# A four-stage graph network kernel: a stage's closing work moved into the next stage, weights and row constants ahead

## The chip, the cores and the metric
One core of a Trainium2 chip runs the whole network in one launch. The metric is the device time of the launch in microseconds. Before the change it is 2981.02 us, the median of three runs (2980.5 to 2981.21). Engines are named as in the profile: PE is TensorE, DVE VectorE, ACT ScalarE, POOL GpSimd, SP the queue that issues all DMAs here.

## The reference
Four residual blocks on `x` of 64 graphs x 128 nodes x 384 features, with an adjacency of 128 x 128 per graph. After each block the sum is normalised:

```python
x = _layernorm(x + _L0_gnn_ref(x, adj, ...), axis=-1)    # gat, 2 layers
x = _layernorm(x + _L1_gnn_ref(x, adj, ...), axis=-1)    # digcn, 2 layers
x = _layernorm(x + _L2_gnn_ref(x, adj, ...), axis=-1)    # attention, 12 heads, adj is a bias
x = _layernorm(x + _L3_gnn_ref(x, adj, ...), axis=-1)    # digcn, 1 layer
```

A gat layer scores with two projections, masks with the adjacency, weights a third projection, normalises the rows (deviation plus 0.001, gain, shift) and takes the positive part. A digcn layer takes a softmax of `h h^T / sqrt(384)`, masks it, and sums a left, a self and a right projection by the upper part, the diagonal and the lower part; then the same kind of normalisation and positive part. The attention block has four 384 x 384 projections and no inner normalisation. (Both digcn stages work on transposed scores, and read the transposed adjacency `adj_t` that gat stores.)

## The kernel before
The four blocks are four stages, `gat_phase`, `digcn_phase` with two layers, `mha_phase`, and `digcn_phase` with one layer. Each is one program block: every engine has its own instruction list, written by hand, and they meet at the block's end, where `Memory.clear` frees the stage's semaphores and all engines pass a barrier (L31). No engine begins the next stage's work before that; only weights and the first graphs are loaded ahead.

Within a stage, 16 iterations each take four graphs as two pairs, p = 0 and 1. A visit is one layer of one pair, so an iteration has n = 2 visits per layer: 4 in gat and the first digcn, 2 in the attention and the last digcn. `halves` (L113) runs the first iteration, a hardware loop of 14, and the last iteration, and then each engine's own `last()`. A visit's opening (transposes, high and low parts of `h`) is issued in the visit before, and its closing in the visit after: PE never waits for a normalisation within a stage.

f32 products are made of three products of rounded operands, `split_product` (L150): high x high, low x high, high x low. A weight of 384 x 384 is loaded into a slot of `raw`, rounded by ACT into `w_hi` (L989 in digcn, L1585 in the attention), and DVE makes the low part `w_lo` (L1137, L1802). This happens at the head of each stage, and for a second layer's three weights at the end of the first visit. The `raw` slots of the next stage are loaded by SP early in a stage.

What closes a pair: DVE's `bn_stats` and `bn_aggr` on the context `cn`, a root on POOL (L351, L921), the normalised `tn`, two affine passes with gain and shift of 768 elements a row (POOL inside a stage, L939 and L945; DVE itself at a stage's end, L616 and L619 in gat), the residual with the positive part (L623, L1229), the second statistics (L559, L1234), another root (L367, L957), the output (DVE L575 in gat, ACT L1069 in digcn, ACT L1625 in the attention) and the store by SP. At a stage's end `last()` does all of this for the last pairs, with the engines one behind the other. Row constants (biases, gains, shifts) are loaded by SP at the head of each stage.

## Time and profile before

| what | us |
|---|---|
| median of 3 runs | 2981.02 |
| profiled execution | 2980.3 |
| its span | 2978.5 |
| PE busy | 2873.7 (96%) |
| DVE busy | 2396.4 (80%) |
| ACT busy | 1932.1 (65%) |
| POOL busy | 1459.4 (49%) |
| PE idle ahead of the second, third and fourth stage | 16.46, 16.91, 5.54 |

The profile is one execution. Busy time excludes waiting; the times of rows count from the span's start. In a row of a timeline stand the start, the duration, the engine, the line, the operation, what it writes and reads, how many are merged, and in brackets the engine's idle time before it with what ended that. TensorE's matmuls overlap their neighbours, so a row's duration is not what it adds. The clock of a stretch is the mean of what the throttle granted, as a share of full.

### The profile page before, as it was taken

The numbers are of one execution on the slowest core, as the hardware profiler recorded it, in microseconds if no ns is written. First come the engines' busy times: TensorE is split into PE (matmuls) and PEld (weight loads), VectorE is DVE, ScalarE is ACT, GpSimd is POOL, SyncE is SP. The second block draws the span as 40 slices with busy tenths as digits, with TensorE's granted clock in tenths as the row PEclk, the third lists the DMA queues.
The fourth block names the chain that finished last, engine by engine and source line by source line (L and its number), as shares of the span: only waits on it lengthen the run. The fifth ranks groups of instructions, "written<-read, shape, count | busy, mean of one in ns | idle before, by whom it ended". The sixth has DMA issues, their size and how long they took to land. (4 is left out here: it accounts for less than half of the span.)

```text
span 2978.5 us, 67543 instructions
## 1 busy us (share of the span) xinstructions
PE 2873.7 (96%) x21632; PEld 2775.5 (93%) x21632; DVE 2396.4 (80%) x5894; ACT 1932.1 (65%) x4979; POOL 1459.4 (49%) x1442
## 2 busy tenths in 40 slices
PE   8999999999997999999999996999999997999997
PEld 7999999999996999999999996899898996999997
DVE  5887887887887888887887886778778786899998
ACT  4444444444444676676676674888888886777776
POOL 1323323323322554554554553555656554777776
PEclk9999999999998999999999998999999998999998
DMA  4011010110112011011011010111111111121211
GB/s 140 29 45 39 28 55 30 33 50 30 42 41 78 28 37 35 26 37 35 26 38 35 26 42 30 58 48 49 37 49 49 37 49 50 54 74 62 74 62 57
DMA packets 124269, 137.39 MB, mean 46 GB/s; under 512 B 8112, under 2 KB 124080, under 8 KB 124208
## 3 DMA queue, kind: packets, MB, share of 16 engines
q1 hardware_dynamic: 124208, 136.62, 14.7%
q8 instruction: 33, 0.54, 0.1%
q14 instruction: 28, 0.23, 0.0%
HBM read 82.06 MB, written 54.53 MB: 46 GB/s over the span
## 5 line engine op out<-in xcount | busy, mean ns | idle before, releaser
L150 PE MATMUL g_pj<-g_w_hi,g_h_hi 128*128 128x384 f32 x2112 | 732.6, 347 | 1.6 <-DVE g_v_lo L1166 0.9
L150 PE MATMUL g_pj<-g_w_hi,g_h_lo 128*128 128x384 f32 x2112 | 712.4, 337 | 0.0
L150 PE MATMUL g_pj<-g_w_lo,g_h_hi 128*128 128x384 f32 x2112 | 484.3, 337 | 0.0
L150 PEld LDWEIGHTS g_pj<-g_w_hi,g_h_hi 128*128 128x128 f32 x2112 | 397.8, 188 | 3.8 <-DVE g_v_lo L1166 1.5
L150 PEld LDWEIGHTS g_pj<-g_w_hi,g_h_lo 128*128 128x128 f32 x2112 | 398.1, 188 | 0.0
L150 PEld LDWEIGHTS g_pj<-g_w_lo,g_h_hi 128*128 128x128 f32 x2112 | 379.1, 188 | 0.0
L953 POOL TENSOR_TENSOR g_own<-g_vself,g_bself 128x384 f32<-128x384 f32 x192 | 193.2, 1012 | 230.5 <-ACT g_bself L1020 162.2
L1613 ACT ACTIVATE mh_e_s<-mh_a_s,mh_nb 128x128 f32<-128x128 f32 x768 | 297.1, 393 | 1.5 <-DVE mh_nb L1703 1.5
L150 PE MATMUL g_pj<-g_h_hi,g_w_hi 128*128 128x256 f32 x1152 | 288.6, 280 | 1.8 <-ACT g_h_hi L407 1.8
L150 PE MATMUL g_pj<-g_h_hi,g_w_lo 128*128 128x256 f32 x1152 | 288.4, 280 | 0.0
L1014 ACT ACTIVATE g_v_hi<-g_pj 128x384 fp32r<-128x384 f32 x384 | 184.4, 485 | 114.6 <-PE g_pj L150 113.8
L1538 POOL TENSOR_TENSOR mh_e_s<-mh_e_s,mh_rd 128x512 f32<-128x512 f32 x192 | 194.6, 1042 | 114.6 <-DVE mh_rd L1720 114.6
L1166 DVE TENSOR_TENSOR g_v_lo<-g_pj,g_v_hi 128x384 fp32r<-128x384 f32 x384 | 205.8, 548 | 24.7 <-ACT g_v_hi L1014 21.9
L351 POOL TENSOR_TENSOR g_sd<-g_vs,half_c 128x2 f32<-128x2 f32 x64 | 44.6, 697 | 361.4 <-DVE g_vs L543 361.4
L420 ACT ACTIVATE g_g_hi<-g_pj 128x512 fp32r<-128x512 f32 x192 | 114.2, 595 | 163.3 <-PE g_pj L150 163.3
L150 PEld LDWEIGHTS g_pj<-g_h_hi,g_w_hi 128*128 128x128 f32 x1152 | 216.9, 188 | 2.2 <-ACT g_h_hi L407 2.2
L150 PEld LDWEIGHTS g_pj<-g_h_hi,g_w_lo 128*128 128x128 f32 x1152 | 217.0, 188 | 0.0
L150 PE MATMUL g_pj<-g_h_lo,g_w_hi 128*128 128x256 f32 x1152 | 203.9, 285 | 0.0
L1544 POOL TENSOR_TENSOR mh_a_half<-mh_a_s 128x768 f32<-128x768 f32 x64 | 117.8, 1841 | 125.6 <-DVE mh_a_s L1697 125.6
L150 PEld LDWEIGHTS g_pj<-g_h_lo,g_w_hi 128*128 128x128 f32 x1152 | 162.7, 188 | 6.7 <-DVE g_h_lo L488 2.9
L514 DVE TENSOR_TENSOR g_g_lo<-g_pj,g_g_hi 128x512 fp32r<-128x512 f32 x192 | 132.2, 688 | 44.8 <-ACT g_g_hi L420 44.8
L939 POOL TENSOR_TENSOR g_t<-g_tn,g_g_row 128x768 f32<-128x768 f32 x62 | 114.9, 1853 | 106.4 <-ACT g_tn L1053 106.4
(191 smaller groups left out, 8194.4 us busy)
## 6 DMA issues: line engine op xcount, KB each, us to landing
x<-o SPq DMA_DIRECT2D x96, 384.0 KB, 2.8
xin<-x SPq DMA_DIRECT2D x96, 384.0 KB, 3.5
xin<-in_x SPq DMA_DIRECT2D x32, 384.0 KB, 3.5
out_x<-o SPq DMA_DIRECT2D x32, 384.0 KB, 2.8
adjin<-in_adj SPq DMA_DIRECT2D x64, 128.0 KB, 3.1
adjin<-adj_t SPq DMA_DIRECT2D x64, 128.0 KB, 3.2
adj_t<-g_adj_t SPq DMA_DIRECT2D x32, 128.0 KB, 1.9
raw<-in_L_gnn_W_left SPq DMA_DIRECT2D x3, 576.0 KB, 4.6
```

What stands on the lines that cost most here:

```text
L150: last = pe.matmul(out, a, b, start=(first and i == 0), stop=(close and i == len(products) - 1))
L351: pool.tensor_tensor(sd[:], vs[:], half_c[:], ALU.pow).then_inc(sd_ready, 1)
L420: i = act.activation(g_hi[:, j], pj[:, j % RING, :].rearrange("p (w b s) -> p w b s", w=2, b=GB), ACT.Copy)
L514: i = dve.tensor_tensor(g_lo[:, j].rearrange("p w b s -> p (w b s)"), pj[:, j % RING, :], g_hi[:, j].bitcast(F32).rearrange("p w b s -> p ...
L939: pool.tensor_tensor(t2[:], tn[:], g_row[:].unsqueeze(1).broadcast_to([P, GB, H]), ALU.mult).then_inc(t2_ready, 1)
L953: pool.tensor_tensor(own[:, b], vself[:, b], bself[:, b], ALU.add).then_inc(own_ready, 1)
L1014: act.activation(v_hi[:, j // 2, j % 2, 0:H], pj[:, j % RING, 0:H], ACT.Copy).then_inc(hi_ready, 1)
L1166: dve.tensor_tensor(v_lo[:, j // 2, j % 2, 0:H], pj[:, j % RING, 0:H], v_hi[:, j // 2, j % 2, 0:H].bitcast(F32), ALU.subtract).then_inc(lo ...
L1538: pool.tensor_tensor(e_s[b][:, heads], e_s[b][:, heads], rd[b][:, heads].unsqueeze(2).broadcast_to([P, HJ, S]), ALU.mult).then_inc(p_ready, 1)
L1544: pool.tensor_tensor(a_half[b][:], a_s[b][:, :, 0:S // 2], a_s[b][:, :, S // 2:S], ALU.add).then_inc(half_ready, 1)
L1613: act.activation(e_s[b][:, h], a_s[b][:, h], ACT.Exp, bias=nb[b][:, h:h + 1], accum_out=esum[b][:, h:h + 1]).then_inc(e_ready, 1)
```

## The change
Three things move.

1. Closing work. gat's `last()` stops behind ACT's `cn`, digcn's behind the sum `dd`, the attention's behind the second pair's `add_x`. A new class `Tail` does the rest in the next stage: in digcn's and the attention's first visit for both pairs of the stage before (for the attention's last pair, in the last digcn, only the second statistics, root, output and store). The affine passes are POOL's there. What is handed over (`cn`, `tn`, `t2`, `t3`, `y`, `xres`, `dd`) lies in tiles of `Shared`. SP stores the moved outputs ahead of the second iteration's loads.
2. Weights. `w_hi` and `w_lo` are shared, six slots. In the last iteration ACT rounds, and DVE splits, weights of the next stage: in gat's and digcn's visits k = 2 and 3 three roundings and two low parts; in the attention's last iteration three roundings and two low parts. The third low part (and the attention's third and fourth) are made in the next stage's first visit.
3. Row constants. `Constants` holds each stage's rows in tiles of its own; gat's SP queue loads those of all later stages behind its loads of the second iteration, 19 DMAs. gat's own are 6 DMAs in place of 5.

In the attention's `last()` the order changes besides: ACT's exponentials of the second graph go ahead of most of the copies, POOL normalises the second graph ahead of the root, and PE transposes the second graph ahead of the first graph's output projection. The attention's buffers `at`, `o_hi` and `o_lo` lie in shared tiles. Line numbers shift, so a row of the change has another number for the same work.

```diff
+        self.w_hi = ctx.enter_context(nc.sbuf_tensor("w_hi", [P, self.SLOTS, KC, H], F32R))
+        self.w_lo = ctx.enter_context(nc.sbuf_tensor("w_lo", [P, self.SLOTS, KC, H], F32R))
+        self.work = sb("work", [4, GB, H])
+        self.cn, self.tn, self.t2, self.t3 = (self.work[:, k] for k in range(4))
+        self.y = [sb(f"y{p}", [GB, H]) for p in range(2)]
+        self.xres = [sb(f"xres{p}", [GB, H]) for p in range(2)]
+        self.dd = sb("dd", [GB])
...
+    def round_weight(self, act, g):
+        w, count, slot = self.jobs[g]
+        act.wait_ge(self.loaded[w], 16 * count)
+        act.activation(self.w_hi[:, slot], self.raw[:, w], ACT.Copy).then_inc(self.w_hi_done, 1)
+    def low_weight(self, dve, g):
+        w, count, slot = self.jobs[g]
+        dve.wait_ge(self.w_hi_done, g + 1)
+        dve.tensor_tensor(self.w_lo[:, slot], self.raw[:, w], self.w_hi[:, slot].bitcast(F32),
+                          ALU.subtract).then_inc(self.w_ready, 1)
...
+class Tail:
...
+    def affine(self, pool):
+        s = self.s
+        pool.wait_ge(self.tn_ready, 1)
+        pool.tensor_tensor(s.t2[:], s.tn[:], self.gain.unsqueeze(1).broadcast_to([P, GB, H]), ALU.mult).then_inc(self.t2_ready, 1)
+        pool.wait_ge(self.t2_ready, 1)
+        pool.tensor_tensor(s.t3[:], s.t2[:], self.shift.unsqueeze(1).broadcast_to([P, GB, H]), ALU.add).then_inc(self.t3_ready, 1)
+    def residual(self, dve):
+        dve.wait_ge(self.t3_ready, 1)
+        dve.scalar_tensor_tensor(self.s.y[1][:], self.s.t3[:], 0.0, self.s.xres[1][:], ALU.max, ALU.add).then_inc(self.y_ready, 1)
+    def store(self, sp, p):
+        at = (2 * (NIT - 1) + p) * GB
+        sp.wait_ge(self.o_ready[p], 1)
+        sp.dma_start(self.out[bass.ds(at, GB)].rearrange("b s h -> s b h"), self.s.o[p][:]).then_inc(self.s.stored[p], 16)
...
+class Constants:
...
+    def load(self, sp):
+        for tile, sources in zip((self.row, self.col), self.sources):
+            for i, a in enumerate(sources):
+                sp.dma_start(tile[:, i], a).then_inc(self.loaded, 16)
...
@@ gat_phase @@
+            for c in later_consts:
+                c.load(sp)
             sp.wait_ge(w_ready, NW)
             shared.load(sp, next_weights)
...
+            def split_weights_ahead(k):
+                for w in (NW, NW + 1) if k == n - 2 else (NW + 2,):
+                    shared.round_weight(act, w)
...
+                if final(it) and k > 1:
+                    split_weights_ahead(k)
...
+                if final(it) and k > 1:
+                    split_weights((NW + k - n + 2,))
             def last():
                 close_sums(n * NIT - 1)
                 add_bias(L - 1, n * NIT - 1)
-                close_stats(n * NIT - 1)
-                close_norm(n * NIT - 1)
-
-                g = 2 * NIT - 1
-                dve.wait_ge(tn_ready, n * NIT)
-                dve.tensor_tensor(t2[:], tn[:], a_row[:].unsqueeze(1).broadcast_to([P, GB, H]), ALU.mult).then_inc(t2_ready, 1)
-                dve.wait_ge(t2_ready, g + 1)
-                dve.wait_ge(t4_ready, g)
-                dve.tensor_tensor(t3[:], t2[:], b_row[:].unsqueeze(1).broadcast_to([P, GB, H]), ALU.add).then_inc(t3_ready, 1)
-                dve.wait_ge(t3_ready, g + 1)
-                dve.wait_ge(xin_free[1], NIT)
-                dve.wait_ge(y_ready, g)
-                dve.scalar_tensor_tensor(y[1][:], t3[:], 0.0, xres[1][:], ALU.max, ALU.add).then_inc(y_ready, 1)
...
@@ digcn_phase @@
+            for p in tail_pairs:
+                tail.store(sp, p)
             for p in range(2):
                 load_x(1, p)
                 load_adj(1, p)
-            sp.wait_ge(w_ready, NW)
+            sp.wait_ge(w_ready, w_first + NW)
             shared.load(sp, next_weights)
+            for p in range(2):
...
+                if first(v) and tail.kind != "mha":
+                    tail.affine(pool)
+                    tail.out_norm(pool, 1)
...
+            if tail.kind != "mha":
+                tail.deviation(pool)
+            for p in tail_pairs[:1]:
+                tail.out_norm(pool, p)
+            pool.wait_ge(consts.loaded, consts.total)
...
+                if first(v) and tail.kind != "mha":
+                    tail.normalise(dve)
                 if l:
                     row_max(it, l, p, v)
                 if has_prev:
                     out_stats(it - 1, k)
                     out_variance(it - 1, k)
                 take_lo(1, v)
+                if first(v):
+                    shared.low_weight(dve, w_first + 2)
                 take_attention(v)
+                if first(v):
+                    tail.output(dve, tail_pairs[0])
                 take_lo(2, v)
                 take_lo(3, v)
+                if first(v) and tail.kind != "mha":
+                    tail.residual(dve)
+                    tail.out_variance(dve, 1)
                 if first(it) and k % 2 == 0 and l < L - 1:
                     split_weights(l + 1)
+                if final(it) and k > 1 and next_weights:
+                    shared.low_weight(dve, w_first + NW + k - n + 2)
                 if has_next:
                     open_visit(nl, np_, v + 1)
                 if done:
                     out_shift(it - 1, k)
+                if first(v) and tail.kind != "mha":
+                    tail.output(dve, 1)
                 if has_prev and pl == L - 1:
                     residual(pi, pp)
             def last():
                 row_sums(n * NIT - 1)
                 add_bias(L - 1, n * NIT - 1)
                 add_own(n * NIT - 1)
                 close_stats(n * NIT - 1)
                 close_sums(1, n * NIT - 1)
+                if next_adj is None:
+                    finish()
...
+            if tail.kind != "mha":
+                tail.variance(dve)
+            tail.out_variance(dve, tail_pairs[0])
             open_visit(0, 0, 0)
-            split_weights(0)
-            dve.wait_ge(c_loaded, 16 * CONSTS)
+            dve.wait_ge(consts.loaded, consts.total)
...
@@ mha_phase @@
+            tail.deviation(pool)
+            tail.out_norm(pool, 0)
+            tail.affine(pool)
+            tail.out_norm(pool, 1)
...
+                if final(it) and k == 0:
+                    shared.round_weight(act, w_first + 4)
             def last():
                 v = n * NIT - 1
                 exps(0, 1, v)
-                take_e(0, (0, 1, 2), v)
                 exps(1, 1, v)
+                take_e(0, (0,), v)
                 exps(2, 1, v)
+                take_e(0, (1, 2), v)
+                shared.round_weight(act, w_first + 5)
                 out_variance(0, v - 1)
                 take_o(0, 0, v)
                 take_e(1, (0, 1, 2), v)
+                take_o(1, 0, v)
                 output(NIT - 1, 0)
-                take_o(1, 0, v)
-                out_variance(1, v)
-                output(NIT - 1, 1)
+                shared.round_weight(act, w_first + 6)
             for b in range(GB):
                 open_visit(b, 0, 0)
-            split_weights(0, 1, 2, 3)
+            shared.round_weight(act, w_first + 3)
...
+                if final(it) and k == 0:
+                    shared.low_weight(dve, w_first + 4)
             def last():
                 v = n * NIT - 1
                 sums(0, v)
+                find_pads(1, v)
                 out_stats(1, 0, v - 1)
-                find_pads(1, v)
                 sums(1, v)
+                shared.low_weight(dve, w_first + 5)
+                take_o(0, 0, v)
                 out_shift(NIT - 1, 0)
-                take_o(0, 0, v)
                 add_x(NIT - 1, 0, 1, 0, v)
-                out_stats(0, 1, v)
                 take_o(1, 0, v)
                 add_x(NIT - 1, 1, 1, 0, v)
-                out_stats(1, 1, v)
-                out_shift(NIT - 1, 1)
-
+            tail.variance(dve)
             for b in range(GB):
                 open_visit(b, 0, 0)
-            for w in range(4):
-                dve.wait_ge(w_hi_done, w + 1)
-                dve.tensor_tensor(w_lo[:, w], raw[:, w], w_hi[:, w].bitcast(F32), ALU.subtract).then_inc(w_ready, 1)
-            dve.wait_ge(c_loaded, 16 * 2)
+            tail.out_variance(dve, 0)
+            tail.normalise(dve)
+            shared.low_weight(dve, w_first + 2)
+            tail.output(dve, 0)
+            shared.low_weight(dve, w_first + 3)
+            tail.residual(dve)
+            tail.out_variance(dve, 1)
+            tail.output(dve, 1)
+            dve.wait_ge(consts.loaded, consts.total)
...
                 attend(0, 1, 0, v, False)
-                project_out(0, 0, v, False)
                 transpose_attention(1, 0, v, False)
                 transpose_attention(1, 1, v, False)
                 transpose_attention(1, 2, v, False)
+                project_out(0, 0, v, False)
...
@@ build @@
+        gat_phase(nc, a["x"], a["adj"], c0, (c1, c2, c3), shared, w0, w1, adj_t, x1, adj_t)
+        digcn_phase(nc, x1, adj_t, 2, c1, ("gat", c0.row[:, 2], c0.row[:, 3]), 6, range(6), shared, w2, a["adj"], x2)
+        mha_phase(nc, x2, a["adj"], c2, ("digcn", c1.row[:, 6], c1.row[:, 7]), 12, (4, 0, 1), shared, w3, adj_t, x3)
+        digcn_phase(nc, x3, adj_t, 1, c3, ("mha", None, None), 16, (4, 0, 1), shared, [], None, a["out"])
```

How the instructions stand on three engines, before and in the change:

DVE in digcn's first visit, from the take of the second projection (`g_v_lo`) on, before (L1137 is the second layer's split, L1143 the second visit's opening):
```order
L1166 TENSOR_TENSOR g_v_lo<-g_pj,g_v_hi 128x384
L1171 TENSOR_TENSOR g_a_lo<-g_au,g_a_hi 128x512
L1166 TENSOR_TENSOR g_v_lo<-g_pj,g_v_hi 128x384 x2
L1137 TENSOR_TENSOR g_w_lo<-raw,g_w_hi 128x1152 x3
L1143 TENSOR_TENSOR g_h_lo<-g_tp,g_h_hi 128x3x128 x2
L1191 COPY g_rs<-g_cx 128x4
```

and in the change, from the first such take behind the diagonal sums to the second visit's opening (L102 is the split of a weight, L195, L173, L179, L183 and L185 are the tail's output, residual and statistics):
```order
L1272 TENSOR_TENSOR g_v_lo<-g_pj,g_v_hi 128x384
L102 TENSOR_TENSOR w_lo<-raw,w_hi 128x1152
L1277 TENSOR_TENSOR g_a_lo<-g_au,g_a_hi 128x512
L195 TENSOR_SCALAR o<-y,g_last_ymv,g_last_yr 128x384 x2
L1272 TENSOR_TENSOR g_v_lo<-g_pj,g_v_hi 128x384 x2
L173 SCALAR_TENSOR_TENSOR y<-work,xres 128x768
L179 BN_STATS g_last_ystats<-y 128x6 x2
L183 BN_AGGR g_last_ymv<-g_last_ystats 128x2 x2
L185 TENSOR_SCALAR g_last_yv<-g_last_ymv 128x2
L102 TENSOR_TENSOR w_lo<-raw,w_hi 128x1152 x3
L1249 TENSOR_TENSOR g_h_lo<-g_tp,g_h_hi 128x3x128 x2
L195 TENSOR_SCALAR o<-y,g_last_ymv,g_last_yr 128x384 x2
```

A low part, an output, a residual, a set of statistics and another output came between the takes and the opening of the second visit.

DVE at the head of the attention, before, from the opening halves (L1684) over the four low parts (L1802) to the first scores:
```order
L1684 TENSOR_TENSOR mh_h_lo<-mh_rb,mh_h_hi 128x3x128 x2
L1802 TENSOR_TENSOR mh_w_lo<-raw,mh_w_hi 128x1152 x4
L1689 TENSOR_TENSOR mh_v_s<-mh_rb,mh_bv_row 128x384
L1697 SCALAR_TENSOR_TENSOR mh_a_s<-mh_sc,adjin 128x3x128 x4
L1684 TENSOR_TENSOR mh_h_lo<-mh_rb,mh_h_hi 128x3x128
```

and in the change, behind the opening halves and the first pair's statistics (L160 is the tail's normalisation, L1815 and L1823 are `take_v` and `scale_scores`):
```order
L160 TENSOR_SCALAR work<-work,mh_last_mv,mh_last_rr 128x384 x2
L102 TENSOR_TENSOR w_lo<-raw,w_hi 128x1152
L195 TENSOR_SCALAR o<-y,mh_last_ymv,mh_last_yr 128x384 x2
L102 TENSOR_TENSOR w_lo<-raw,w_hi 128x1152
L173 SCALAR_TENSOR_TENSOR y<-work,xres 128x768
L179 BN_STATS mh_last_ystats<-y 128x6 x2
L183 BN_AGGR mh_last_ymv<-mh_last_ystats 128x2 x2
L185 TENSOR_SCALAR mh_last_yv<-mh_last_ymv 128x2
L195 TENSOR_SCALAR o<-y,mh_last_ymv,mh_last_yr 128x384 x2
L1815 TENSOR_TENSOR mh_v_s<-mh_rb,c_row 128x384
L1823 SCALAR_TENSOR_TENSOR mh_a_s<-mh_sc,adjin 128x3x128 x4
```

Two of four low parts left the place, and the closing of two pairs came in ahead of `take_v`.

ACT in the attention's `last()`, before (L1613 exponentials, L1601 copies of transposed attention, L1606 rounding, L1625 output):
```order
L1613 ACTIVATE mh_e_s,mh_esum<-mh_a_s,mh_nb 128x128 x16
L1601 ACTIVATE mh_at<-mh_sc 128x512 x3
L1613 ACTIVATE mh_e_s,mh_esum<-mh_a_s,mh_nb 128x128 x8
L1619 ACTIVATE mh_yv<-mh_ymv 128x2
L1606 ACTIVATE mh_o_hi<-mh_ra 128x384
L1601 ACTIVATE mh_at<-mh_sc 128x512 x3
L1625 ACTIVATE o<-mh_y,mh_ynm,mh_yr 128x384 x2
L1606 ACTIVATE mh_o_hi<-mh_ra 128x384
```

and in the change (L1735, L1723, L1728 and L1747 are the same; L96 rounds a weight):
```order
L1735 ACTIVATE mh_e_s,mh_esum<-mh_a_s,mh_nb 128x128 x20
L1723 ACTIVATE work<-mh_sc 128x512
L1735 ACTIVATE mh_e_s,mh_esum<-mh_a_s,mh_nb 128x128 x4
L1723 ACTIVATE work<-mh_sc 128x512 x2
L96 ACTIVATE w_hi<-raw 128x1152
L1741 ACTIVATE mh_yv<-mh_ymv 128x2
L1728 ACTIVATE w_hi<-mh_ra 128x384
L1723 ACTIVATE work<-mh_sc 128x512 x3
L1728 ACTIVATE w_hi<-mh_ra 128x384
L1747 ACTIVATE o<-y,mh_ynm,mh_yr 128x384 x2
L96 ACTIVATE w_hi<-raw 128x1152
```

Of the eight exponentials behind the three copies four now stand ahead of them all and four behind the first; the second pair's variance and output left, and two roundings came.

## Rows read from the trace of the kernel before
**Rows 1.** Stretches: length, busy PE, PEld, DVE, ACT, POOL, clock, DMA share, GB/s
```profile
1000.00:1100.00 100.00, 99.40 (x615) 97.81 (x614) 79.92 (x218) 68.94 (x156) 50.91 (x55) 1.00 0.09 28
...
900.00:950.00 50.00, 31.52 (x174) 30.03 (x173) 35.49 (x85) 24.67 (x49) 11.71 (x18) 0.76 0.20 58
1800.00:1850.00 50.00, 24.60 (x163) 22.87 (x162) 27.90 (x62) 18.62 (x34) 10.56 (x12) 0.76 0.07 24
2500.00:2550.00 50.00, 39.13 (x243) 36.52 (x236) 25.61 (x64) 29.19 (x72) 19.16 (x24) 0.81 0.16 47
```

**Rows 2.** Timeline, gat's end: start, duration, engine, line, operation, idle before and releaser
```profile
886.83 0.69 DVE L514 TENSOR_TENSOR g_g_lo<-g_pj,g_g_hi 128x512 fp32r<-128x512 f32 x1 [0.81 <-ACT g_g_hi L420]
...
901.28 1.05 ACT L433 ACTIVATE g_cn<-g_cx,g_rden 128x384 f32<-128x384 f32 x2 [2.51 <-DVE g_cx L531]
...
907.62 0.96 DVE L623 SCALAR_TENSOR_TENSOR g_y<-g_t,g_xres 128x768 f32<-128x768 f32 x1
...
911.70 1.01 DVE L559 BATCH_NORM_STATS2 g_ystats<-g_y 128x6 f32<-128x384 f32 x2
...
914.11 0.87 DVE L575 TENSOR_SCALAR o<-g_y,g_ymv,g_yr 128x384 f32<-128x384 f32 x2 [0.81 <-POOL g_yr L367]
...
916.67 1.51 PE L1323 MATMUL g_tp<-ident,xin 128*128 128x128 f32 x6 [16.46 <-PEq L31]
```

**Rows 3.** Timeline, the first visit of digcn, into the second
```profile
922.44 0.66 PE L150 MATMUL g_pj<-g_w_hi,g_h_hi 128*128 128x384 f32 x1 [0.37 <-DVE g_w_lo L1137]
...
926.45 0.56 DVE L1166 TENSOR_TENSOR g_v_lo<-g_pj,g_v_hi 128x384 fp32r<-128x384 f32 x1 [1.62 <-ACT g_v_hi L1014]
...
930.47 3.27 ACT L989 ACTIVATE g_w_hi<-raw 128x1152 fp32r<-128x1152 f32 x3
...
931.66 3.89 DVE L1137 TENSOR_TENSOR g_w_lo<-raw,g_w_hi 128x1152 fp32r<-128x1152 f32 x3 [0.50 <-ACT g_w_hi L989]
...
942.06 0.55 DVE L1166 TENSOR_TENSOR g_v_lo<-g_pj,g_v_hi 128x384 fp32r<-128x384 f32 x1
...
942.66 0.44 PE L150 MATMUL g_pj<-g_w_hi,g_h_hi 128*128 128x384 f32 x1 [0.67 <-DVE g_v_lo L1166]
```

**Rows 4.** Costliest groups of the page: line, operation, count, busy, mean ns, idle
```profile
L939 POOL TENSOR_TENSOR g_t<-g_tn,g_g_row 128x768 f32<-128x768 f32 x62 | 114.9, 1853 | 106.4 <-ACT g_tn L1053 106.4
```

**Rows 5.** One line's instructions (min/median/max ns), then the timeline of POOL and DVE
```profile
L1171 DVE TENSOR_TENSOR g_a_lo<-g_au,g_a_hi x96: 678/684/1732, 929.1 to 2953.6; 128x512 fp32r<-128x512 f32 x96
...
926.10 1.43 POOL L931 TENSOR_TENSOR g_au<-g_e_s,g_masks 128x256 f32<-128x256 f32 x2 [8.23 <-ACT g_e_s L1036]
...
2523.05 3.90 DVE L1137 TENSOR_TENSOR g_w_lo<-raw,g_w_hi 128x1152 fp32r<-128x1152 f32 x3
...
2526.02 2.23 POOL L931 TENSOR_TENSOR g_au<-g_e_s,g_masks 128x256 f32<-128x256 f32 x2 [6.04 <-ACT g_e_s L1036]
```

**Rows 6.** Timeline, end of digcn with two layers and start of mha
```profile
1795.38 0.96 DVE L1146 TENSOR_TENSOR g_h_lo<-g_h_f,g_h_hi 128x768 fp32r<-128x768 f32 x1 [1.97 <-ACT g_h_hi L1008]
...
1816.13 0.16 DVE L1180 SCALAR_TENSOR_TENSOR g_dd<-g_den 128x2 f32<-128x2 f32 x1
...
1828.74 0.87 PE L1812 MATMUL mh_rb<-ident,xin 128*128 128x128 f32 x3 [16.91 <-PEq L31]
...
1836.05 0.58 PE L150 MATMUL mh_ra<-mh_h_hi,mh_w_hi 128*128 128x256 f32 x1 [4.29 <-DVE mh_w_lo L1802]
...
1846.03 0.56 DVE L1689 TENSOR_TENSOR mh_v_s<-mh_rb,mh_bv_row 128x384 f32<-128x384 f32 x1 [7.49 <-PE mh_rb L150]
```

**Rows 7.** Timeline, end of mha and start of digcn with one layer
```profile
2503.21 0.23 DVE L1717 RECIPROCAL mh_rec<-mh_esum 128x12 f32<-128x12 f32 x1 [5.88 <-ACT mh_e_s L1613]
...
2504.02 3.04 POOL L1538 TENSOR_TENSOR mh_e_s<-mh_e_s,mh_rd 128x512 f32<-128x512 f32 x3
...
2518.78 1.51 PE L1323 MATMUL g_tp<-ident,xin 128*128 128x128 f32 x6 [5.54 <-PEq L31]
```

**Rows 8.** Stretch after digcn's start, the same columns as rows 1
```profile
916.70:924.80 8.10, 6.77 (x25) 6.10 (x26) 5.07 (x10) 4.79 (x7) 1.13 (x3) 0.50 0.77 206
```

317 lines of the change are left out of this document (174 added, 143 removed).

## The prediction
> **What bounds the kernel now.** I read the stretches first. In the middle of a stage TensorE is busy 99.4 of 100 us at full clock; the three 50 us stretches that hold a stage change keep it busy 31.5, 24.6 and 39.1 us, and there the granted clock averages 0.76 to 0.81 of full [rows 1]. So nothing is to be had inside the stages, and some 55 us lie in the three changes. The timeline of the first change (gat to digcn, all engines) says what they consist of. TensorE ends, and the pair's last context goes through ScalarE (`cn`, from 901.28). From there only VectorE and GpSimd work, on the closing of the last two pairs; the last output starts at 914.11 and ends at 914.98. Its store is issued, all engines meet, and TensorE starts again at 916.67 after 16.46 us [rows 2]. From the last compute to TensorE's restart are 1.69 us; some 1.5 of them I keep at each change, since the block's end stays. After the restart VectorE splits three weights (3.9 us for three, 1.30 each) and TensorE waits for them only 0.37 us; VectorE idles 1.62 us ahead of its first take, and from 931.66 it has no idle time up to the take that TensorE waits for (0.67 us idle before 942.66) [rows 3]. So the first visit has little room on VectorE, and that decides what the moved work costs.
>
> **The change, part by part.** Sums are against the profiled execution (2980.3 us, span 2978.5); the median of the runs shown, 2981.02, stands 0.7 above it.
>
> *First change, the gap.* Everything from the closing statistics to the store leaves gat's end. The end is then ScalarE's `cn`, 901.28 + 1.05 = 902.33. Ahead of it gat's last two visits get new work: a rounding costs ScalarE 1.09 us (3.27 for three), a low part VectorE 1.30 [rows 3]. In the visit before the last VectorE has 0.81 us idle ahead of the take at 886.83 [rows 2], so about 0.5 us of the low part is paid; in the last visit the second low part ends about 0.4 us after the context. So the end is at about 903.2, and with 1.5 us for the meeting TensorE restarts at 904.6 in place of 916.67: **12.05 us** earlier.
>
> *First change, the first visit.* The weights are ready, so the 0.37 us go. But VectorE now also closes the two pairs: ahead of the first take the statistics of both pairs and the normalisation, which fit in front of the scores and in the idle 1.62 us plus the 3.9 us that the split took; behind it a low part (1.30), an output (0.87), the residual (0.96, as a 768-wide pass alone), the statistics of a pair with their aggregate and epsilon (914.11 less 0.81 idle less 911.70: 1.6) [rows 2], and only then the second layer's split, which takes 3.9 us as before. I walked VectorE's order through with these durations. It comes out of the fourth take about when it does now, pays the residual and statistics (2.6) in full less the 0.5 us that it waited for the rounding, and the second output (0.87) behind the opening of the next visit. That is 3.3 us late, relative to the restart, at the take that TensorE waits for at 942.66 [rows 3], and nothing behind that wait catches it up.
>
> *First change, the port.* GpSimd's two affine passes (1.85 us each [rows 4]) now run beside this. Where both engines read SBUF tensors, the trace shows them stretched: the split of the attention takes 0.68 us by its median and up to 1.73, and GpSimd's two attention products take 1.43 us in the first change but 2.23 in the third, where VectorE's last weight split runs until 2526.9 [rows 5]. Bounds for one low part beside GpSimd: nothing, and 1.05 us (1.73 - 0.68). I take 0.9, near the upper end, since the low part falls into the second pass. First change: 12.05 - 3.3 - 0.9 = **7.9 us** (6.6 to 8.8; 12.4 with no late VectorE at all).
>
> *Second change (digcn to mha).* The end becomes the `dd` sum, 1816.13 + 0.16. Ahead of it, in the visit before the last, ScalarE's two roundings (2.2 us) stand before the conversions that VectorE already waits 1.97 us for [rows 6]; I take 1.65 us of delay, as VectorE's next wait absorbs part. So 1817.95, and the restart at 1819.2 in place of 1828.74: **9.55 us**. Then the query projection, which waits until 1836.05 (4.29 us for the weights, 7.31 after the restart), starts as soon as the second graph's halves are there, 3.65 us after it: **+3.65**. About a us of TensorE's work that now follows the clock's rise then falls ahead of it: -0.5. VectorE carries 9 us of moved work between the halves and `take_v` (1846.03, 7.5 us idle before it now [rows 6]): by its order, with the residual behind GpSimd's passes, it would be 0.75 us late there, and two low parts beside GpSimd add 2 x 1.05; 0.7 us are given back by the wait for the scores behind it. **-2.2.** Second change 10.5 us (8.9 to 12.7).
>
> *Third change (mha to digcn).* Here ScalarE's order counts. The second graph's exponentials end behind three copies; VectorE waits 5.88 us for them until 2503.21, GpSimd's normalisation starts at 2504.02 (3.04 us) [rows 7]. With the copies one later and two last, the exponentials end near 2499.6 and the normalisation starts near 2500.4. From there: last third of the normalisation 2503.4, transposes until 2504.2, the first output projection 2.3, attention 1.2, rounding 0.5, second projection 2 to 3, add 0.6: 2510.3 to 2511.3. The closing of the second pair is gone. Restart at about 2512.6 in place of 2518.78, and 0.37 us of weight wait: **6.5 us** (5.2 to 7.5). The tail that is left for digcn's first visit is one statistic, one output and one low part.
>
> *The rest at nothing.* The constants' 19 loads move to gat's SP queue behind the second iteration's loads, tens of microseconds ahead of the next; gat waits for one load more at its start, bounded by a load's issue, 0.5 us. SP now waits for the moved output ahead of the second iteration's loads, and behind it stand four loads and the next weights; the first of them is wanted a whole iteration later, so 10 us of delay are covered. GpSimd's last root stands ahead of the next visit's masks: that wait ends with VectorE's statistics, before the first user. ScalarE's copy of the second residual waits for the moved one, in the next visit. The end of the kernel is unchanged.
>
> Sum: 7.9 + 10.5 + 6.5 = 24.9 us off 2980.3, so 2955.4 profiled and, 0.7 above, **2956 us**. Its own range is 2952 to 2959. About 0.2%, 6 us, is what a measurement can tell from no change here.
>
> **Rivals.**
> *Free cover.* VectorE's moved work fits, or TensorE is not waiting for it: then 12.4 + 12.7 + 6.5 = 31.6, 2949.4 us. For it: 7.5 us of idle VectorE in mha's first visit. Against: the uninterrupted chain to 942.66 [rows 3].
> *Blocked whole passes.* A low part that comes second waits out a whole 1.85 us pass, and the diagonal sums likewise: 3.7 us per first visit in place of 0.9 and 2.1. That gives 12.05 - 3.3 - 3.7 = 5.05, 9.55 + 3.65 - 0.5 - 3.8 = 8.9, and 6.5: 20.5 us, 2960.5. For it: the median-to-maximum step of the split [rows 5]; against: no row stretched by a whole pass. The Trainium skill's page SBUF — State Buffer, section Who interferes with whom, states this rule, that such an instruction, with two SBUF inputs against a GpSimd read, blocks fully until the other has ended. By that rule the time would be this rival's; the trace agrees that both engines lengthen, and shows at most 1.05 us of it.
> *The gap stays.* Another engine or queue holds the block's end: then only the weights help (0.37 + 3.65 - 0.5 + 0.37), 2977 us, no change. Against it, the last records of all engines belong to the closing.
> *Slower: the clock.* After the first restart TensorE worked 6.77 of 8.1 us at half clock, 1.2 GHz, before it went full [rows 8]. If the new waits in the first visits kept it at half, each us of full-clock work would cost one more. To lose 25 + 6 us it takes some ten more us of work in each of the three first visits, that is almost to their ends; from 8 us each the gain is gone. 2987 us. For it: two new waits of 2 to 3 us per change; against it, the mean of 0.76 in 900 to 950 is the 24 us from the end of work to 925 at half and all else full [rows 1].
>
> **How the numbers follow.** Forecast 0.61, blocked passes 0.17, free cover 0.15, gap stays 0.04, slower 0.03. Faster by over 0.2% are the first three, 0.93; same 0.04; slower 0.03. The range takes in free cover, but not the best end of all three terms, and blocked passes with 2 us beyond: 2949 to 2963.
>
> **What would show it.** TensorE's waits at the three blocks' ends should read near 4, 6 and 2.5 us, and its wait for the query projection 0.6 us. In digcn's first visit TensorE should wait some 3 us for VectorE's opening halves of the second visit, and 1 to 2 us more for that visit's first take; in mha's, 2 us more than now for the second visit's halves. Low parts of 1.35 us at median with some near 2.4 would show the port. The forecast is wrong if the restarts come over 2 us away from these places, if the low clock lasts over 10 us behind a restart, or if waits appear at the second iteration's loads.

## The result and the profile after

The changed kernel takes 2940.03 us (median of four runs, 2938.71 to 2942.69) against 2981.11 for the kernel before beside it (2980.5 to 2982.53): a ratio of 0.9863, 95% interval 0.9846 to 0.988. That is 41.1 us less where 24.9 were forecast, and it lies outside the range of 2949 to 2963. The profiled execution is the one of 2938.71.

First part of the page of after (busy time, share, instructions):

```profile
span 2937.0 us, 67539 instructions
PE 2855.7 (97%) x21632; PEld 2754.0 (94%) x21632; DVE 2404.7 (82%) x5899; ACT 1924.0 (66%) x4968; POOL 1470.8 (50%) x1446
```

TensorE was busy for 2873.7 us before. It now does the same 21632 matmuls in 18.0 us less, and that is 18.0 of the 41.5 us by which the span fell from 2978.5. No term of the prediction shortens TensorE's work.

TensorE's waits come next, from the timeline of after: the stage changes in order, with a few of the rows behind the wait at 1791.27.

```profile
904.04 1.47 PE L1449 MATMUL g_tp<-ident,xin 128*128 128x128 f32 x6 [3.35 <-PEq L31]
...
926.59 0.45 PE L294 MATMUL g_pj<-w_hi,g_h_hi 128*128 128x384 f32 x1 [2.85 <-DVE g_h_lo L1249]
...
934.87 0.44 PE L294 MATMUL g_pj<-w_hi,g_h_hi 128*128 128x384 f32 x1 [1.76 <-DVE g_v_lo L1272]
...
1791.27 0.44 PE L1464 MATMUL g_us<-ident,g_e_s 128*128 128x128 f32 x2 [2.82 <-ACT g_e_s L1137]
...
1794.39 0.52 PE L294 MATMUL g_pj<-w_hi,g_h_hi 128*128 128x384 f32 x1
1794.71 0.47 PE L294 MATMUL g_pj<-w_hi,g_h_lo 128*128 128x384 f32 x1
1795.02 0.34 PE L294 MATMUL g_pj<-w_hi,g_h_hi 128*128 128x384 f32 x1
1795.19 0.34 PE L294 MATMUL g_pj<-w_hi,g_h_lo 128*128 128x384 f32 x1
...
1808.97 0.88 PE L1945 MATMUL mh_rb<-ident,xin 128*128 128x128 f32 x3 [5.78 <-PEq L31]
...
1812.74 0.55 PE L294 MATMUL mh_ra<-mh_h_hi,w_hi 128*128 128x256 f32 x1 [0.67 <-ACT mh_h_hi L1710]
...
1828.99 0.77 PE L1945 MATMUL mh_rb<-ident,xin 128*128 128x128 f32 x3 [4.22 <-DVE mh_h_lo L1810]
...
2465.23 3.11 PE L1993 MATMUL mh_sc<-ident,mh_e_s 128*128 128x128 f32 x12 [5.98 <-POOL mh_e_s L1658]
...
2480.42 0.85 PE L1449 MATMUL g_tp<-ident,xin 128*128 128x128 f32 x6 [1.68 <-PEq L31]
```

The restarts of [rows 2], 16.46 us at 916.67, and [rows 6], 16.91 at 1828.74, are now 3.35 at 904.04 and 5.78 at 1808.97. The third was 5.54 at 2518.78 and is 1.68 at 2480.42. The wait for the query projection fell from 4.29 [rows 6] to 0.67. New are the 2.85 and 1.76 us behind gat, in the first digcn, and the 2.82 us ahead of that digcn's end. The 4.22 us ahead of the attention's second halves have grown. The last two stood so in the timeline of before:

```profile
1801.34 0.44 PE L1338 MATMUL g_us<-ident,g_e_s 128*128 128x128 f32 x2 [0.22 <-ACT g_e_s L1036]
...
1849.83 0.62 PE L1812 MATMUL mh_rb<-ident,xin 128*128 128x128 f32 x2 [2.70 <-DVE mh_h_lo L1684]
```

Most of these waits are near the forecast ones; the 2.82 was forecast only as a delay of 1.65 us in the work behind it. TensorE's idle time, span less busy time, fell from 104.8 to 81.3 us. Inside the loops told of next it grew by 1.3, so the stage changes lost some 25 us of it.

The rest stands where I had not looked. For each hardware loop (14 of a stage's 16 iterations) I took the window from its first matmul to the first behind it. The windows of gat, first digcn, attention and last digcn before (columns: stretch, length, busy us and count of PE, PEld, DVE, ACT, POOL, granted clock, DMA share, GB/s):

```profile
84.00:853.97 769.97, 769.97 (x5770) 756.46 (x5769) 620.49 (x1624) 369.20 (x701) 239.64 (x225) 1.00 0.12 38
990.45:1767.79 777.34, 772.80 (x4763) 762.09 (x4762) 627.13 (x1711) 537.03 (x1205) 411.25 (x449) 1.00 0.11 33
1885.88:2460.67 574.79, 572.00 (x6050) 518.55 (x6048) 462.81 (x869) 478.13 (x1793) 342.12 (x281) 1.00 0.14 45
2562.05:2943.33 381.28, 381.28 (x2354) 378.71 (x2353) 358.26 (x925) 287.01 (x645) 298.00 (x309) 1.00 0.22 67
```

and the same four of after:

```profile
84.00:854.03 770.03, 770.03 (x5770) 755.51 (x5770) 621.05 (x1624) 368.64 (x701) 239.58 (x225) 1.00 0.13 38
982.16:1755.40 773.24, 767.33 (x4764) 756.52 (x4763) 631.24 (x1711) 535.84 (x1206) 411.52 (x449) 1.00 0.11 33
1864.83:2429.87 565.04, 562.29 (x6056) 508.76 (x6056) 462.96 (x869) 478.16 (x1793) 341.91 (x281) 1.00 0.15 46
2520.93:2901.65 380.72, 380.72 (x2354) 376.46 (x2353) 356.55 (x925) 286.83 (x645) 297.22 (x309) 1.00 0.22 67
```

The columns to read are length, PE's busy time, its count and the clock. The loops issue the same matmuls, the clock is full throughout, and TensorE is hardly idle. Yet the first digcn's loop is 4.1 us shorter and the attention's 9.75. From one matmul's start to the next start, the attention's query and key matmuls of 256 columns step by 120 ns before and 113 after; the first digcn's of 384 columns step by 175 to 177 before and 173 after. Two rows of the attention that are six such steps apart, before and after:

```profile
2000.10 0.28 PE L150 MATMUL mh_ra<-mh_h_hi,mh_w_hi 128*128 128x256 f32 x1
...
2000.82 0.52 PE L150 MATMUL mh_ra<-mh_h_lo,mh_w_hi 128*128 128x256 f32 x3
```

```profile
2000.04 0.28 PE L294 MATMUL mh_ra<-mh_h_hi,w_hi 128*128 128x256 f32 x1
...
2000.72 0.50 PE L294 MATMUL mh_ra<-mh_h_lo,w_hi 128*128 128x256 f32 x3
```

Between the loops lie a stage's last visits, the gap and the next stage's first visits. All parts together, in us of the profiled executions (the third column is an experiment told below):

| part | before | after | after, h back |
|---|---|---|---|
| gat, start to the loop's end | 854.0 | 854.0 | 854.8 |
| gat to digcn, from loop to loop | 136.5 | 128.1 | 128.3 |
| first digcn's loop | 777.3 | 773.2 | 777.4 |
| digcn to attention | 118.1 | 109.4 | 110.6 |
| attention's loop | 574.8 | 565.0 | 574.7 |
| attention to digcn | 101.4 | 91.1 | 92.7 |
| last digcn, loop and end | 416.5 | 416.1 | 416.2 |

The three rows of stage changes lose 27.3 us, the two loops 13.9. (The visits beside a change run at the new pace too, so with `h` back the three rows lose 24.4.)

### The profile page after: what moved, and what is told of

The parts are those of the page before. It is cut to its first block and busy times, and to the rows that moved or that the text cites. A ratio compares the mean times of both kernels' runs of the same rounds, so it can differ in the third digit from the quotient of the medians.

```text
span 2937.0 us, 67539 instructions
## 1 busy us (share of the span) xinstructions
PE 2855.7 (97%) x21632; PEld 2754.0 (94%) x21632; DVE 2404.7 (82%) x5899; ACT 1924.0 (66%) x4968; POOL 1470.8 (50%) x1446
## 5 line engine op out<-in xcount | busy, mean ns | idle before, releaser
L294 PE MATMUL g_pj<-w_hi,g_h_hi 128*128 128x384 f32 x2112 | 730.0, 346 | 5.2 <-DVE g_h_lo L1249 3.1
L294 PE MATMUL g_pj<-w_hi,g_h_lo 128*128 128x384 f32 x2112 | 712.3, 337 | 0.0
L294 PE MATMUL g_pj<-w_lo,g_h_hi 128*128 128x384 f32 x2112 | 483.5, 337 | 0.0
L294 PEld LDWEIGHTS g_pj<-w_hi,g_h_hi 128*128 128x128 f32 x2112 | 399.0, 189 | 9.2 <-DVE g_h_lo L1249 3.4
L294 PEld LDWEIGHTS g_pj<-w_hi,g_h_lo 128*128 128x128 f32 x2112 | 399.4, 189 | 0.0
L294 PEld LDWEIGHTS g_pj<-w_lo,g_h_hi 128*128 128x128 f32 x2112 | 378.5, 188 | 0.0
L1735 ACT ACTIVATE mh_e_s<-mh_a_s,mh_nb 128x128 f32<-128x128 f32 x768 | 297.0, 394 | 1.6 <-DVE mh_nb L1829 1.6
L294 PE MATMUL g_pj<-g_h_hi,w_hi 128*128 128x256 f32 x1152 | 289.3, 281 | 1.8 <-ACT g_h_hi L528 1.8
L294 PE MATMUL g_pj<-g_h_hi,w_lo 128*128 128x256 f32 x1152 | 288.9, 280 | 0.0
L294 PEld LDWEIGHTS g_pj<-g_h_hi,w_hi 128*128 128x128 f32 x1152 | 217.5, 189 | 2.2 <-ACT g_h_hi L528 2.2
L294 PEld LDWEIGHTS g_pj<-g_h_hi,w_lo 128*128 128x128 f32 x1152 | 217.4, 189 | 0.0
```

The lines of the kernel that those rows point to most:

```text
L294: last = pe.matmul(out, a, b, start=(first and i == 0), stop=(close and i == len(products) - 1))
L1735: act.activation(e_s[b][:, h], a_s[b][:, h], ACT.Exp, bias=nb[b][:, h:h + 1], accum_out=esum[b][:, h:h + 1]).then_inc(e_ready, 1)
```

## The experiments

**Where the operand tiles lie.** The two loops do no work that the change touches, so I looked at what else it did to them. The weights' parts and the working buffers became shared tiles, and so `h_hi` and `h_lo` lie elsewhere in SBUF. The weights begin 192 bytes behind a multiple of 512 in both kernels. By this remainder, `h` went from 256 to 384 in the digcn stages, from 192 to 384 in the attention, and from 256 to 352 in gat. My theory (A) was that the place of these tiles sets the pace of the matmuls. The rival (B) was that other buffers, or what ends when, set it. Two runs turn it around: the kernel before with `h` where the change put it, and the changed kernel with `h` put back.

```diff
 (before, digcn)
+        m.sb("pad", [32])
         h_f = m.sb("h_f", [KC, GB, S])
 (before, attention)
+        m.sb("pad", [48])
         h_hi = [...]
```

> The kernel before, with nothing changed but one empty tile of 128 bytes ahead of h_f in both digcn stages and one of 192 bytes ahead of h_hi in mha, so that the tiles of h lie at the same remainder of their address by 512 bytes as in the change (384; before: 256 in digcn, 192 in mha). Theory A (the 16 us that the loops gained come from where the operands lie: in mha the 256-column matmuls of query and key follow each other every 120 ns before and every 113 ns in the change, with the same instructions): mha's loop 10 us shorter, digcn with two layers 4 to 5, digcn with one layer about 1, the gaps between stages unchanged at 16.5, 16.9 and 5.5; 2965 us. Rival B (the loops gained because less work or other work runs beside them, or because the weights are shared tiles): unchanged, 2981 us.

Measured: 2965.06 us (2963.9 to 2968.9), ratio 0.9949 (0.9932 to 0.9965).

```diff
 (after, digcn)
+        m.sb("pad", [96])
         h_f = m.sb("h_f", [KC, GB, S])
 (after, attention)
+        m.sb("pad", [80])
         h_hi = [...]
```

> The changed kernel with an empty tile of 384 bytes ahead of h_f in both digcn stages and of 320 bytes ahead of h_hi in mha, so that h lies at the remainders of the kernel before (256 and 192). Theory A: the loops are as slow as before (mha 10 us longer, digcn 5 and 1), the stage changes keep their gain: 2956 us. Rival B: unchanged, 2940 us.

Measured: 2955.69 us (2954.95 to 2956.89), ratio 0.9918 (0.9902 to 0.9935). The loops of the first digcn and the attention in the kernel before with h moved:

```profile
990.50:1763.07 772.57, 766.72 (x4762) 756.03 (x4761) 628.65 (x1709) 535.63 (x1205) 409.92 (x449) 1.00 0.11 33
1881.21:2450.28 569.07, 566.33 (x6057) 512.80 (x6060) 463.10 (x869) 478.05 (x1794) 342.19 (x281) 1.00 0.15 45
```

and in the changed kernel with h put back:

```profile
983.07:1760.47 777.40, 772.75 (x4763) 762.00 (x4763) 627.55 (x1711) 536.46 (x1206) 411.82 (x449) 1.00 0.11 33
1871.03:2445.73 574.70, 571.94 (x6050) 518.49 (x6048) 463.05 (x869) 478.11 (x1793) 342.37 (x282) 1.00 0.15 45
```

The 15.7 us between the changed kernel's two layouts and the 14.6 in the kernel before (against its 2979.65 in these runs) are A's. The pad moves every tile allocated behind it, so the runs show that the layout does it, with `h` the operand that was aimed at. What the change does by its work alone is the distance of the run with h put back: 2979.65 - 2955.69 = 24.0 us, against the forecast 24.9. (Each of the two layouts against its own runs of before: 41.1 - 24.0 = 17.1 us.) One thing did not fit: the attention's loop in the kernel before fell by 5.7 us only, and not by 10. Half of its 256-column matmuls step by 113 or 114 ns there and half by 117 to 119, 115.6 on average. The profiled execution is the slowest of its four, at 2968.9 us; the other three took 2963.9 to 2965.5, and no trace shows their loops.

To see whether the distance between weights and `h` decides, I moved the weights in the kernel before to 0 and `h` to 192 in every stage.

```diff
 (all four stages)
+        m.sb("padw", [80])
         w_hi = m.sb("w_hi", ...)
 (gat, digcn: [32]; attention: [48])
+        m.sb("pad", [32])
         h_f = m.sb("h_f", [KC, GB, S])
```

> The kernel before with 320 bytes ahead of w_hi in gat, digcn and mha and a second empty tile ahead of h, so that the weights lie at remainder 0 and h at 192 in every stage. If what counts is how far apart the two operands lie (h minus w 192, as in the change), mha and digcn are as fast as in the change and gat's 256-column projections also go from 118 to 113 ns (about 3500 of them: 15 us): 2950 us. If the place of h alone counts (192 was the slow one in mha), mha's query and key stay at 120 ns and the total is near 2981 us.

Measured: 2963.12 us (2962.46 to 2964.73), ratio 0.9945 (0.9928 to 0.9961). Neither: the first digcn's loop fell to 772.8 and the attention's to 566.0, at 113 ns, so `h` at 192 is not slow by itself; but gat's 256-column projections kept 118 ns and its loop 768.6. So the same distance is fast in two stages and slow in gat.

Gat gained nothing by the change. So I moved its tiles in the changed kernel, `h` to 384 as in the fast stages and the projections `g_hi` to 64.

```diff
 (after, gat)
+        m.sb("pad", [8])
         h_f = m.sb("h_f", [KC, GB, S])
...
+        m.sb("padg", [48])
         g_hi = m.sb("g_hi", [KC, 2, GB, S], F32R)
```

> The changed kernel with 32 bytes ahead of gat's h_f and 192 bytes ahead of its g_hi: gat's h moves from remainder 352 to 384 (192 from the weights, as in the other stages), and g lies 192 from h. Theory A with distance: gat's 256-column projections go from 117 to 113 ns and the scores from 120 to 113 ns: some 15 and 8 us, 2917 us. Rival B: unchanged, 2940 us.

Measured: 2931.04 us (2926.45 to 2931.59), ratio 0.9831 (0.9814 to 0.9847). 224 bytes of padding give 9 us by the medians, 7.5 when each kernel is set against its own runs of before (48.6 - 41.1), and this beats both kernels. Gat's loop in it:

```profile
85.86:844.29 758.43, 755.19 (x5771) 738.95 (x5771) 620.06 (x1625) 369.33 (x701) 239.71 (x225) 1.00 0.13 39
```

It is 11.6 us shorter than in after, with TensorE now waiting 3.2 us of it.

Two more runs ask how far the remainder within 512 bytes is the rule. In the first, everything from `h` on lies 512 bytes higher in the changed kernel (`m.sb("pad", [128])` ahead of `h` in every stage).

> The changed kernel with every tile from h on lying 512 bytes higher in gat, both digcn stages and the attention; nothing else. If only the place within 512 bytes sets the pace of the matmuls, all four loops keep their lengths (770.0, 773.2, 565.0, 380.7 us) and the time stays at 2940 us. If the pace hangs on the absolute place, or any shift of tiles scatters it, at least one loop moves by 4 us or more.

Measured: 2942.25 us (2940.67 to 2942.46), ratio 0.9867 (0.9851 to 0.9883); the loops are 769.9, 773.2, 565.1 and 380.7 us. So it is not any shift that scatters the pace: this one left it alone. In the other, the kernel before gets gat's remainders as well (`m.sb("padh", [32])` ahead of `h_f`, `m.sb("padg", [48])` ahead of `g_hi`, on top of the first experiment).

> The kernel before with the tiles moved in all stages and nothing else: the 128 and 192 bytes of the first run in the digcn stages and the attention, and in gat 128 bytes ahead of h and 192 ahead of the projections, so that both lie in gat where they lay in the fastest placed kernel (384 and 64 within 512). If those remainders set the pace whatever the rest of the layout, gat's loop goes from 769.9 to 758.4 us as it did there, and the time from 2965.1 to 2953.5 us. If the pace hangs on more than that, gat's loop stays near 770 or falls in between, 2965 to 2956.

Measured: 2958.38 us (2953.78 to 2961.92), ratio 0.9921 (0.9904 to 0.9938). Gat's loop fell to 763.2, a little over halfway, and the attention's to 566.8, although its tiles lie at the very addresses of the first experiment, where it was 569.1. Two neighbouring iterations of this attention loop, the 256-column matmuls at 115.6 ns in the one and at 113.3 in the other:

```profile
1955.31:1995.93 40.62, 40.42 (x434) 36.59 (x433) 33.07 (x63) 34.28 (x129) 24.43 (x22) 1.00 0.15 45
1995.93:2036.31 40.38, 40.18 (x434) 36.35 (x433) 33.07 (x63) 34.27 (x129) 24.43 (x22) 1.00 0.16 45
```

Six of the loop's 14 iterations go at the slower pace and eight at the faster; in the first experiment all go at the slower. So one and the same placement has two paces, within one execution, with the other engines equally busy. Gat shows the like: with the same addresses as in the run of 758.4 its loop took 761.9 in a later run ("Put together", below). The 763.2 here is 1.3 from that, so it does not show that gat's remainders failed. The layout moves the pace, as undoing and redoing it showed, but it is not all that sets it, and one profiled execution of a layout is not its whole story: the four of this run spread over 8.1 us, those of before beside it over 5.5. The rule stays open.

**The waits that the moved work leaves.** In after 8.7 us of new or longer waits stand beside the stage changes (2.85, 1.76, 2.60 more for the exponentials, 1.52 more for the attention's second halves). I tried to take these away by order alone, tiles untouched.

```diff
 (digcn, ScalarE: two roundings behind the visit's last copy; VectorE: both low parts in the last visit)
-                if final(it) and k > 1 and next_weights:
+                if final(it) and k == n - 1 and next_weights:
                     split_weights_ahead(k)
...
                 take_self(1, k % 2, v)
+                if final(it) and k == n - 2 and k > 1 and next_weights:
+                    split_weights_ahead(k)
...
                 take_attention(v)
+                if final(it) and k == n - 1 and k > 1 and next_weights:
+                    shared.low_weight(dve, w_first + NW)
 (digcn, VectorE: second layer's split)
-                if first(it) and k % 2 == 0 and l < L - 1:
-                    split_weights(l + 1)
+                if first(it) and k == 1 and L > 1:
+                    split_weights(4, 5)
...
+                if first(v) and L > 1:
+                    split_weights(3)
 (attention, VectorE)
-            tail.output(dve, 0)
             shared.low_weight(dve, w_first + 3)
             tail.residual(dve)
             tail.out_variance(dve, 1)
+            tail.output(dve, 0)
             tail.output(dve, 1)
```

> Three of the waits that the moved work costs, each taken away by order alone, the tiles left where they are. (A) In the first digcn's last visits the two roundings go behind the visit's other ScalarE work and both low parts into the last visit: the 2.82 us wait for the exponentials falls back to the 0.22 of before. (B) Of its second layer's weights one is split behind the opening of the second visit and two in the second visit, in place of three ahead of that opening: the waits of 2.85 and 1.76 us fall to under 1.5 together. (C) In the attention's start the first pair's output goes behind the residual, away from GpSimd's two affine passes: it takes 0.87 us in place of 3.91, and the wait for the second visit's halves goes from 4.22 to between 1.5 and 2.7. Together 6.5 to 8.5 us less: 2932 to 2934 us. If the waits are not these instructions' doing, the same waits stand elsewhere in the same visits and the time stays at 2940.

Measured: 2939.18 us (2938.09 to 2939.63), ratio 0.9857 (0.9841 to 0.9874): no gain that the measurement can tell. TensorE's waits in this run's timeline:

```profile
931.43 0.69 PE L294 MATMUL g_pj<-w_hi,g_h_hi 128*128 128x384 f32 x1 [3.43 <-DVE g_v_lo L1274]
...
1787.83 0.44 PE L1470 MATMUL g_us<-ident,g_e_s 128*128 128x128 f32 x2 [0.66 <-ACT g_e_s L1137]
...
1806.10 0.87 PE L1951 MATMUL mh_rb<-ident,xin 128*128 128x128 f32 x3 [7.92 <-PEq L31]
...
1826.22 0.87 PE L1951 MATMUL mh_rb<-ident,xin 128*128 128x128 f32 x3 [5.10 <-DVE mh_h_lo L1816]
```

Most of what was cut came back behind. The 2.82 became 0.66, and the gap grew from 5.78 to 7.92: TensorE's last matmul came earlier against VectorE's last work (the `dd` sum), which ended 6.7 us behind it where it had been 4.6. The 2.85 and 1.76 became one of 3.43. (The 1.76 is no constant: it reads 3.35 in the run 512 bytes up and 3.34 in the run with the attention's old order below, which leave this place alone.) The 4.22 became 5.10, and VectorE's and GpSimd's rows of the two kernels tell why. In after, timeline of VectorE and of GpSimd at the attention's start:

```profile
1815.40 1.35 DVE L102 TENSOR_TENSOR w_lo<-raw,w_hi 128x1152 fp32r<-128x1152 f32 x1
1816.66 3.91 DVE L195 TENSOR_SCALAR o<-y,mh_last_ymv,mh_last_yr 128x384 f32<-128x384 f32 x2
...
1815.60 2.84 POOL L167 TENSOR_TENSOR work<-work,c_row 128x768 f32<-128x768 f32 x1
1818.52 1.84 POOL L169 TENSOR_TENSOR work<-work,c_row 128x768 f32<-128x768 f32 x1
```

and with late splits:

```profile
1812.52 2.62 DVE L102 TENSOR_TENSOR w_lo<-raw,w_hi 128x1152 fp32r<-128x1152 f32 x2
1818.81 0.96 DVE L173 SCALAR_TENSOR_TENSOR y<-work,xres 128x768 f32<-128x768 f32 x1 [3.67 <-POOL work L169]
...
1812.73 4.12 POOL L167 TENSOR_TENSOR work<-work,c_row 128x768 f32<-128x768 f32 x1
1816.92 1.85 POOL L169 TENSOR_TENSOR work<-work,c_row 128x768 f32<-128x768 f32 x1
```

In after the output, two instructions in one row, takes 3.91 us where it took 0.87 [rows 2]; it ends just behind the second affine pass. With late splits the two low parts go first at their own pace (1.31 each), and GpSimd's first pass starts 0.2 us behind them and takes 4.12 in place of 1.85 [rows 4]: its 1.85 counted from the low parts' end at 1815.14 would end at 1816.99, and it ended at 1816.85. Whoever came first worked, and the other waited it out. The Trainium skill's page SBUF — State Buffer, section Who interferes with whom, says that the two engines share a pair of ports and that the second of two such instructions blocks until the first has ended, and that a VectorE `tensor_scalar` can be one of them: both pairs of rows agree.

So the passes on GpSimd are no cover for VectorE here. I put them on VectorE:

```diff
-            tail.affine(pool)
...
             tail.normalise(dve)
+            tail.affine(dve)
```

(in the attention's start, and likewise in the first visit of the first digcn).

> The changed kernel with the two affine passes of the moved closing on VectorE (0.96 us each in the kernel before) in place of GpSimd, behind the normalisation, in the first visits of the first digcn and the attention. If GpSimd's passes and VectorE's instructions take turns at the memory, taking them off GpSimd gives back what the turns cost: the low part of 2.46 us takes 1.35, the output of 3.91 takes 0.87, the wait for the attention's second halves falls from 4.22 to 2.7, and in the first digcn the 1.9 us fill VectorE's idle 2.83 us ahead of its first take, so that 2.85 + 1.76 fall by 1 to 2 us together: 2936.5 to 2938 us. If the late waits are only the amount of VectorE's own work, 3.8 us more of it make each of the two first visits up to 1.9 us longer: 2941 to 2944 us.

Measured: 2939.72 us (2939.27 to 2939.96), ratio 0.986 (0.9845 to 0.9875). Neither number came: no change. The mechanism is there, for in the attention's start the two rows now read, in VectorE's timeline:

```profile
1817.20 1.35 DVE L102 TENSOR_TENSOR w_lo<-raw,w_hi 128x1152 fp32r<-128x1152 f32 x1
1818.47 0.87 DVE L195 TENSOR_SCALAR o<-y,mh_last_ymv,mh_last_yr 128x384 f32<-128x384 f32 x2
```

TensorE's waits read 1.85 and 3.35 in the first digcn (2.85 and 1.76), 5.34 in the gap (5.78) and 4.62 ahead of the attention's second halves (4.22). The turns had cost VectorE 3.04 us on the output and 1.11 on the first digcn's low part (2.46 for 1.35), and the four passes now cost it 4.26 (three of 0.96, one of 1.38): the two choices come out equal.

**The attention's end.** The third term rests on an order. I put the order of `last()` back on all four engines and left the closing moved.

```diff
 (ScalarE)
                 exps(0, 1, v)
+                take_e(0, (0, 1, 2), v)
                 exps(1, 1, v)
-                take_e(0, (0,), v)
                 exps(2, 1, v)
-                take_e(0, (1, 2), v)
 (likewise GpSimd's root, VectorE's statistics, TensorE's first output projection)
```

> The changed kernel with the order of the attention's last() on ScalarE, VectorE, GpSimd and TensorE as it was before the change; the closing of the last pair stays moved. By the prediction's third term the order is worth the 3.6 us by which the second graph's exponentials end earlier, and the moved closing the rest: 2943.5 us, with TensorE's start of the last digcn some 3.6 us later. If the order is worth nothing (the copies were not what held the exponentials), 2940.

Measured: 2945.43 us (2943.72 to 2948.39), ratio 0.9878 (0.9861 to 0.9894). TensorE's timeline shows the wait for the first output projection that the new order had taken away; before it read 2.78 at 2503.70.

```profile
2478.46 1.33 PE L294 MATMUL mh_ra<-w_hi 128*128 128x384 f32 x3 [4.16 <-ACT w_hi L1728]
```

From the attention loop's end to the last digcn's first matmul the profile has 54.60 us against 50.55 in after: the order is worth 4.1 us there (3.6 forecast). Before it was 58.11, so the moved closing is worth the other 3.5.

**Put together.** The late splits on the kernel with gat's tiles moved:

> The three edits of the run with late splits on the kernel whose gat tiles were moved (2931.0 us). The edits stand in other stages than the tiles, so they should add: 6.5 to 8.5 us less, 2922.5 to 2924.5 us. If the two share a cause, less.

Measured: 2927.69 us (2926.44 to 2928.65), ratio 0.9821 (0.9805 to 0.9837). It is 3.4 us less than without them, half of what was expected, and the four runs of each overlap (2926.45 to 2931.59 without). Next, a second kernel on gat's moved tiles: the affine passes on VectorE, the second layer's split and the two roundings as in late splits, and the low parts in VectorE's idle places:

```diff
 (digcn, VectorE)
                 take_lo(0, v)
+                if final(it) and k == n - 1 and next_weights:
+                    shared.low_weight(dve, w_first + NW)
 (attention, VectorE)
             tail.variance(dve)
-            for b in range(GB):
-                open_visit(b, 0, 0)
+            open_visit(0, 0, 0)
+            shared.low_weight(dve, w_first + 1)
+            open_visit(1, 0, 0)
```

> The kernel with gat's tiles moved (2931.0 us), with the affine passes on VectorE as in the run beside, the second layer's split as in the run with late splits (one behind the second visit's opening, two in the second visit), and for the attention's weights: two roundings at the end of the visit before the last, one low part in the last visit ahead of the shift, where VectorE idles, and the second low part in the attention's start between the two graphs' halves, where it idles 1.58 us. The first digcn's late waits of 2.85 + 1.76 fall to about 1, the 2.82 to 0.3 to 0.7, the gap of 5.78 to about 4.5, and 4.22 to 2.7: 9 us less, 2922 us. If the waits only change places again, as in the run with late splits, 2927 to 2928 us.

Measured: 2927.79 us (2922.29 to 2929.87), ratio 0.9815 (0.9802 to 0.9829). The expected 2922 did not come; the time is that of the expectation's other case, in which the waits only change places. Last, on this kernel, statistics and outputs of the moved closing a visit later, and two of the second layer's three splits in the first visit in place of one:

```diff
 (digcn, VectorE; the attention's two outputs go behind open_visit(1) and take_v(1))
-                if first(v) and tail.kind != "mha":
+                if second(v) and tail.kind != "mha":
                     tail.output(dve, 1)
```

> The second best version with the moved closing spread over visits that have idle time on VectorE, nothing else. In the first digcn the second statistics of the last pair and both outputs go from the first visit to the second, and two of the second layer's three splits stand in the first visit, one in the second: 1.9 us less on VectorE ahead of the second visit's takes. In the attention both outputs go from the start to places behind the second halves of the next visit, where VectorE waits for the scores: 1.7 to 2.6 us less ahead of the first take of values. If the remaining waits of 3.75 and 4.41 us are VectorE's amount of work in the first visit, they fall to about 2 and to 2.0 to 2.7: 3.5 to 4 us less than that version's 2927.8, 2924 us. If they come from something that the closing doesn't set (the clock, ScalarE's conversions, the scores), 2928 us.

Measured: 2930.86 us (2928.14 to 2931.44), ratio 0.9832 (0.9818 to 0.9845): a miss. The attention's wait of 4.41 us fell to 2.71, near what was expected, the first digcn's rose from 3.75 to 4.36, and the time did not follow. The best versions are those of 2927.7 and 2927.8 us, which the runs cannot tell apart.

## Why the prediction was wrong, and where it was right

**The step that failed** stands in its first paragraph: "So nothing is to be had inside the stages, and some 55 us lie in the three changes." A TensorE that is busy 99.4 of 100 us at full clock [rows 1] was taken for a TensorE that can't be faster. But busy is not work done: the same matmuls went through the first digcn's loop in 4.1 us less and through the attention's in 9.75 less, with TensorE idle for no more than 5.9 and 2.8 us of them. The change's shared tiles were costed at nothing, as bookkeeping, and the two layout experiments show that they were worth about 15 us (14.6 to 17.1). With `h` put back, the time is 2955.7, next to the forecast 2956.

**The terms** were right in sum and off in two sizes (first number forecast, then the profile of after, then with `h` put back). The forecast's own pieces don't quite close: VectorE's 3.3 is 2.97 by its parts, the restarts at 904.6 and 1819.2 leave a little less than the 1.5 us for the meeting, and the third change's end adds up to 2510.8 to 2511.8. Added up anew they give 24.7 in place of 24.9, so nothing hangs on it.

- *First change:* 7.9; 8.3; 8.2. The gap's 12.05 measured 12.7, and VectorE's lateness of 3.3 + 0.9 measured 4.3. Its two waits were foreseen as 3 and 1 to 2 us and read 2.85 and 1.76.
- *Second change:* 10.5; 8.7; 7.5. The restart moved by 7.4 to 7.8 in place of 9.55. ScalarE's two roundings cost TensorE 2.6 us (the 2.82 for 0.22) where I took 1.65, and TensorE then ran at half clock for 3.5 us: the rows from 1791.27 on, where a 384-column matmul follows the last by 0.32 us up to 1795.02 and by 0.17 behind it. The next view gives that stretch a clock of 0.57. With late splits the wait is 0.66 and the clock stays full (last view below). That second price of a wait was not in the sum; nor was its repetition behind the 4.22. The query's 0.67 was foreseen as 0.6.
- *Third change:* 6.5; 10.3; 8.7. The order gave 4.1 for 3.6, the moved closing 3.5 for 2.6. The rest, 2.3 us beside the 0.37 of the weights, goes with the clock: before, TensorE restarted into 7 us of half clock; now it waits only 1.68 us and keeps more of it. I had put nothing there.

Windows of after behind the waits (columns as above; the clock is the third number from the end):

```profile
1791.00:1795.00 4.00, 3.73 (x13) 3.73 (x14) 2.89 (x12) 1.98 (x6) 2.10 (x3) 0.57 0.00 0
1795.00:1800.00 5.00, 5.00 (x30) 5.00 (x30) 3.20 (x5) 3.72 (x7) 3.47 (x2) 1.00 0.00 0
...
1829.00:1834.00 5.00, 5.00 (x41) 4.44 (x42) 4.21 (x7) 3.96 (x19) 3.60 (x3) 0.66 0.13 17
...
2480.00:2491.00 11.00, 9.40 (x61) 8.97 (x61) 6.58 (x22) 4.65 (x13) 4.31 (x9) 1.00 0.00 1
```

and of before behind its third restart:

```profile
2519.00:2526.00 7.00, 5.67 (x23) 5.00 (x23) 4.00 (x8) 5.42 (x11) 0.98 (x3) 0.52 0.56 157
```

The clock there is 1.00 in after and 0.52 before. It doesn't hang on the work alone: in the run 512 bytes up, with the same order, the clock was 0.72 in the first six us or so behind that restart, although TensorE waited the same 1.68 us, and from the restart to the last digcn's loop it took 42.0 us for 40.5. So about 1.5 us of the third term seems to belong to the one execution profiled.

The same window with late splits, around its wait of 0.66 us:

```profile
1787.00:1792.00 5.00, 4.34 (x26) 4.18 (x26) 3.28 (x14) 3.27 (x11) 2.13 (x3) 1.00 0.00 0
```

**The rivals.** *Free cover* (2949) fell: TensorE waits for VectorE where it was said to. *Blocked whole passes* had its mechanism right and its price wrong. A low part took 2.49 us for 1.35 and an output 3.91 for 0.87, so instructions do wait out a pass, which I had held to be at most 1.05 us. But the first change lost no more than forecast, and taking the passes off GpSimd altogether changed the time by 0.3 us. *The gap stays* and *the clock* fell with the restarts.

## What to carry to other kernels

A change that moves buffers is a change to every loop that reads them: compare the length of an untouched loop and its count of instructions before and after, and undo the layout alone before crediting the edit. A TensorE at 99% busy and full clock can still be 1.7% from its best pace (574.8 against 565.0 us for the attention's loop), and a few bytes of padding, tried per stage, are a cheap search. Judge a layout by several executions: the same one can run at two paces. Where a late engine's own work is the bound, reordering moves the wait instead of removing it, and a wait that lets the clock fall is paid a second time behind it.

## What was not expected of the hardware

- The pace of matmuls changes when their tiles are moved: 113 to 120 ns per 256-column matmul in the attention and in gat, 173 to 177 per 384-column one, all at full clock. A layout 512 bytes higher kept the pace. In the changed kernel, remainders of 384 (`h`), 192 (weights) and 64 (`g_hi`) were the best tried. But the same addresses gave the attention 113.3 in some iterations and 115.6 in others of one loop. What sets the pace was not found.
- Behind a wait of 2.82 us the granted clock stood at the lower level (1.2 GHz of 2.4) for 3.5 us; behind one of 0.66 us at the same place it stayed full. Behind the same restart, with the same wait of 1.68 us, it was 1.00 in one run and 0.72 in another.
- A VectorE output that reads one tensor from SBUF, beside its per-row scalars, waited for GpSimd's pass as fully as a two-tensor subtraction did: 3.91 us for 0.87.
